# Graph attention on eight cores: a buffer of its own for the dst product, and three of sixteen node blocks in plain fp32 instead of four

### What is the reference?

```python
h = x @ W.T                                   # x: 8192 x 256, W: 256 x 256
src, dst = h @ a1, h @ a2
e = leaky_relu(src[:, None] + dst[None, :], 0.2)
e = where(adj == 0, -9e15, e)                 # adj: 8192 x 8192 int32
h_prime = softmax(e, axis=1) @ h
out = layernorm(x + h_prime)
```

### Which lines change?

`x_dot` takes the dst product from batch 2 on; the first two batches still use `x_work`. Before batch m (m > 2) writes it, VectorE waits for the dots of all earlier batches instead of the `x_lo` of batch m−2. ScalarE's scaling of x now waits for that `x_lo` in the first round too. Blocks at positions 3, 11 and 15 of every sixteen are whole, so 7, 23, 39 and 55 become split.

```diff
-WHOLE = tuple(range(3, BLOCKS, 4))
+WHOLE = tuple(b for b in range(BLOCKS) if b % 16 in (3, 11, 15))
@@
         x_whole = sb("x_whole", [P, WHOLE_SLOTS, F])
+        x_dot = sb("x_dot", [P, QUAD, F])
@@
+        def dot_work(m):
+
+            return work(m) if m < X_SLOTS else x_dot[:, 0:len(batch(m)), :]
@@ x_dst_product
-            if m >= X_SLOTS:
-                wait_x_lo(eng, 0, m - X_SLOTS)
-            ops.tensor_tensor(work(m), x_blocks(m), dst_vec[:, :].unsqueeze(1).broadcast_to([P, len(batch(m)), F]),
+            if m > X_SLOTS:
+                eng.wait_ge(dots_step, m)
+            ops.tensor_tensor(dot_work(m), x_blocks(m), dst_vec[:, :].unsqueeze(1).broadcast_to([P, len(batch(m)), F]),
                               ALU.mult).then_inc(made, 1)
@@ act_dst
-                last = nc.scalar.activation(work(m)[:, k, :], work(m)[:, k, :], ACT.Copy, accum_out=dst[:, b:b + 1])
+                last = nc.scalar.activation(dot_work(m)[:, k, :], dot_work(m)[:, k, :], ACT.Copy,
+                                            accum_out=dst[:, b:b + 1])
@@ act_scale_x
-            elif m >= X_SLOTS:
+            if m >= X_SLOTS:
                 wait_x_lo(act, r, m - X_SLOTS)
```

### Where does the old version spend its time?

One profiled execution on the slowest core, in us unless ns is written; L12 is line 12 of the kernel. 1 busy time (PEld: TensorE's weight loads), 2 busy tenths in 40 slices (PEclk: granted clock), 3 DMA queues, 4 the chain that ended last, 5 costly groups with the idle time before them and its releaser, 6 DMA issues.

```text
span 226.4 us, 2663 instructions; the slowest of 8 cores (224.2 to 226.4 us)
## 1 busy us (share of the span) xinstructions
PE 207.8 (92%) x780; PEld 145.7 (64%) x780; DVE 187.2 (83%) x194; ACT 132.2 (58%) x310; POOL 147.1 (65%) x72
## 2 busy tenths in 40 slices
PE   5677898999999999999999999999999999999940
PEld 3525555576777767676767685858585858587730
DVE  0049999798989898989898989898989999790580
ACT  2059769756666666666666666666666672341460
POOL 0046866787878787777878786969695989900200
PEclk9699999999999999999999999999999999999996
DMA  3999999999999999574755465646554700000023
GB/s 72 215 374 317 323 337 319 336 338 328 321 341 342 319 326 295 203 216 159 194 178 198 173 192 181 194 171 189 172 205 163 203 9 0 3 0 0 0 93 103
DMA packets 14292, 45.84 MB, mean 202 GB/s; under 512 B 1856, under 2 KB 4416, under 8 KB 13376
## 3 DMA queue, kind: packets, MB, share of 16 engines
q1 hardware_dynamic: 14272, 45.62, 62.7%
HBM read 44.57 MB, written 1.05 MB: 201 GB/s over the span
## 4 chain that ended last, share of the span: by engine, by line
PE 78%; DMA 5%; DVE 4%; POOL 4%; SPq 3%; issue 2%; ACT 1%; POOLq 0%
PE acc L725 52%; PE acc L736 24%; DMA x_sb<-x 5%; POOL w_lo L391 4%; SPq L325 2%; DVE res L622 1%; DVE x_work L277 1%; PE sum_ps L774 1%; PE row_ps L774 1%; PE sum_ps L790 1%; DVE bn L650 1%; DVE sum_ps L582 1%; DVE w L551 1%; ACT res L518 0%; ACT w_hi L475 0%
## 5 line engine op out<-in xcount | busy, mean ns | idle before, releaser
L391 POOL TENSOR_TENSOR w_lo<-w,w_hi 128x1024 fp32r<-128x1024 f32 x48 | 114.6, 2395 | 37.0 <-ACT w_hi L475 24.3
L475 ACT CAST w_hi<-w 128x1024 fp32r<-128x1024 f32 x47 | 49.3, 1050 | 59.9 <-DVE w L551 59.9
L551 DVE SCALAR_TENSOR_TENSOR w<-row_ps,node_q,adj_sb 128x1024 f32<-128x1024 f32 x63 | 80.4, 1277 | 1.5 <-PE acc L736 1.5
L585 DVE SCALAR_TENSOR_TENSOR sum_ps<-w,node_v,sum_ps 128x1024 f32<-128x1024 f32 x63 | 80.6, 1279 | 0.1
L725 PE MATMUL acc<-w_hi,x_hi 128*128 128x512 f32 x192 | 57.7, 421 | 1.6 <-ACT w_hi L468 1.4
L736 PE MATMUL acc<-w,x_whole 128*128 128x512 f32 x128 | 57.7, 592 | 0.0
L725 PE MATMUL acc<-w_lo,x_hi 128*128 128x512 f32 x192 | 52.2, 394 | 2.8 <-POOL w_lo L391 2.8
L725 PE MATMUL acc<-w_hi,x_lo 128*128 128x512 f32 x192 | 51.3, 389 | 0.0
L725 PEld LDWEIGHTS acc<-w_hi,x_hi 128*128 128x128 f32 x192 | 35.6, 188 | 17.1 <-issue 11.0
L725 PEld LDWEIGHTS acc<-w_lo,x_hi 128*128 128x128 f32 x192 | 35.5, 188 | 12.6 <-POOL w_lo L391 5.6
L725 PEld LDWEIGHTS acc<-w_hi,x_lo 128*128 128x128 f32 x192 | 36.0, 188 | 7.6
(11 more groups left out here) (56 smaller groups left out, 73.8 us busy)
## 6 DMA issues: line engine op xcount, KB each, us to landing
adj_sb<-adj SPq DMA_DIRECT2D x64, 512.0 KB, 6.2
x_sb<-x SPq DMA_DIRECT2D x7, 1024.0 KB, 15.0
rows_t<-x_rows_t SPq DMA_DIRECT2D x2, 512.0 KB, 9.8
x_sb<-x SPq DMA_DIRECT2D x2, 512.0 KB, 10.1
res<-x_rows SPq DMA_DIRECT2D x1, 1024.0 KB, 22.9
out<-res SPq DMA_DIRECT2D x4, 256.0 KB, 2.3
w_nat<-W SPq DMA_DIRECT2D x1, 256.0 KB, 3.1
w_t<-W_t SPq DMA_DIRECT2D x1, 256.0 KB, 19.7
```

Of the source, the lines that this page charges most:

```text
L391: nc.gpsimd.tensor_tensor(w_lo[:, b % RING, :], w[:, b % RING, :], w_hi[:, b % RING, :].bitcast(F32), ALU.subtract).then_inc(lo_ready, 1)
L475: nc.scalar.copy(w_hi[:, b % RING, :], w[:, b % RING, :]).then_inc(hi_ready, 1)
L551: nc.vector.scalar_tensor_tensor(w[:, b % RING, :], row_ps[:, :], node_q[:, b:b + 1], adj_block(b).bitcast(U32), ALU.max, ALU.min).then_in ...
L585: made = nc.vector.scalar_tensor_tensor(sum_ps[:, :], w[:, b % RING, :], v, sum_ps[:, :], ALU.mult, ALU.add)
```

### How fast was the old version?

| | before |
|---|---|
| time, median of 3 runs | 228.37 us (228.15 to 229.7) |
| profiled execution, its own time | 228.21 us |
| its span on the slowest core (5) | 226.4 us (all cores 224.2 to 226.4) |
| PE busy | 207.8 us, 92% |
| DVE busy | 187.2 us, 83% |
| POOL busy | 147.1 us, 65% |
| ACT busy | 132.2 us, 58% |
| chain that ended last | PE 78%, DMA 5%, DVE 4%, POOL 4% |

### What did the forecast say?

TensorE was taken as the limit from 46.2 us on. The ramp's +2.8 +0.7 −0.2 and −2.1 from blocks 23, 39 and 55 gave +1.2 us: 229.5 us, 8 times in 10 between 227.0 and 231.3.

### What happened to the run time?

Change in run time: +1.9%.

The changed kernel takes 233.09 us (232.71 to 233.74, 4 runs) beside 228.84 us for the kernel before in the same comparison: ratio 1.0191, 95% interval 1.016 to 1.0223, so slower by about 4.3 us. The profiled execution took 232.8 us, its span on the slowest core (4) is 231.0 us, and all cores lie between 227.9 and 231.0.

A forecast was written before the change was run, and what follows sets the result against it.

The forecast's parts named there:

- the early wait: Near 31 us, the product of blocks 12 to 15 waits for the dots of blocks 8 to 11: +2.8 us.
- the two halves of the sum: Ramp: +2.8, +0.7 and −0.2 us; later: −2.1 us from blocks 23, 39 and 55; together +1.2 us.
- the conversion of block 7: In the ramp, split block 7 needs 4.2 us of GpSimd instead of 3.43, so it costs 0.7 us more.
- The step that failed: From 46.2 us on, VectorE waits removed by the separate buffer lie beside a TensorE without gaps and pay nothing.
- each later conversion: Blocks 23, 39 and 55 go from whole (3.43 us) to split (2.72), worth 0.71 us each on TensorE.
- The rival that was named: GpSimd falls behind in runs of seven split blocks, later conversions pay nothing: 231.7 us; slower by over 1% had 0.22.
- The other rival: The ramp absorbs the slip and all four conversions pay: 225.5 us; faster by over 1% had chance 0.13.

### Why the prediction failed: right about the early wait, wrong about who sets the pace later

The kernel went from 228.84 to 233.09 us (ratio 1.0191, interval 1.016 to 1.0223). The forecast was 229.5 with a range to 231.3.

**The main cause of the slowdown** is two costs of nearly the same size, and each was taken away by itself. VectorE's dst product and GpSimd's subtractions, which all read two operands from SBUF, now run at the same time and hold each other up: with the product's second operand taken from PSUM from blocks 16 to 19 on, TensorE's stretch from block 3 to block 63 fell from 180.42 to 177.83 us, 2.6 us. (That kernel multiplies x by another tensor than the dst vector: it measures the cost and does not compute the attention.) And the product of blocks 12 to 15 waits for ScalarE's dots of blocks 8 to 11, since both use the one new buffer: with the earlier of the two products put back into the old buffer as well, the stretch fell on to 175.44, another 2.4 us; that edit alone, without the PSUM operand, brought 2.0 us of the whole time back (ratio 1.0103 instead of 1.0191). With both away the kernel was faster than before (ratio 0.9937, interval 0.9917 to 0.9958).

**Right: the early wait.** The forecast was that the product near 31 us must wait for dots that end near 33.8, and that all of it shows, because GpSimd's low half of block 4 waits for the product and TensorE for that half: 2.8 us. The changed kernel shows VectorE idle for 2.79 us and TensorE for 3.26, where it stood for 0.43 before.

**Right, but only without the hold-ups: the two halves of the sum.** The forecast was +3.3 us in the first blocks and −2.1 from blocks 23, 39 and 55. With the product's operand in PSUM the trace has +3.4 (29.12 us from block 3 to 11, beside 25.70) and −2.2 (148.71 from there to block 63, beside 150.89). The sum was thus that of a kernel in which the late products never meet GpSimd. Within the +3.3 the parts fit less well than their total: with the early product put back as well, the first blocks took 26.74 us, so the early wait was worth 2.4 us where 2.8 was entered, and the rest, the conversion of block 7 among it, 1.0 where 0.5 was. (GpSimd's two instructions for block 7, 1.84 and 2.40 us, less the 3.43 of a whole block make 0.8, not the 0.7 entered, and 228.37 + 1.2 is 229.6, not 229.5; neither matters here.)

**The step that failed** is that the VectorE waits which the buffer removes lie "beside a TensorE that never stops, so they pay nothing", and with it that each later conversion pays its 0.71 us. The sum counted TensorE alone, and put what the product and GpSimd do to each other at nothing. The waits did pay nothing, but they had kept the product off GpSimd's subtractions: in the kernel before, the product came when GpSimd's `x_lo` was done, after a whole block that has no low half, and the next low half waited for the product. Without the wait the products from blocks 16 to 19 on took 1.77 to 2.80 us instead of 1.23. VectorE's sixteen blocks then last 46.49 us, busy all the while, where TensorE would need 45.65:

```profile
57.68 2.75 DVE L282 TENSOR_TENSOR x_dot<-x_sb,dst_vec 128x1024 f32<-128x1024 f32 x1
...
104.17 2.80 DVE L282 TENSOR_TENSOR x_dot<-x_sb,dst_vec 128x1024 f32<-128x1024 f32 x1
```

The four products in it (2.75, 1.78, 2.33 and 1.78 us) take 3.7 us more than four of 1.23, so without the hold-ups VectorE would have stayed under TensorE, at an estimated 42.8. With the buffer alone and every fourth block whole, the products met GpSimd too (1.78 us each from 58 us on), and it cost nothing after block 11: VectorE's sixteen blocks took 44.97 us there, TensorE's 46.43. So VectorE set the pace, and three conversions gave 0.56 us on the traced core instead of 2.1; on the three cores where they gave 2.1, the first blocks lost 6.0 instead of 4.4, and the sum is the same. In the first blocks the low half of block 7 took 3.35 us instead of 2.40, which accounts for most of the rest: +4.4 there instead of +3.3.

**The rival that was named** for the slow side (GpSimd falls behind in the runs of seven split blocks, 231.7 us) had the place partly right and the mechanism wrong: undisturbed, GpSimd's thirteen low halves (2.40 us) and four `x_lo` (three of 1.85, one of 2.41) take 39.2 us of sixteen blocks, against TensorE's 45.65, and the gaps went when only the product's operand moved. The other rival, that the first blocks absorb the slip, is out by the +4.4.

**It could have been read before.** The trace of the kernel before has products that ran beside a low half, in its first blocks:

```profile
25.22 2.40 POOL L391 TENSOR_TENSOR w_lo<-w,w_hi 128x1024 fp32r<-128x1024 f32 x1 [0.31 <-ACT w_hi L475]
...
26.36 2.33 DVE L277 TENSOR_TENSOR x_work<-x_sb,dst_vec 128x1024 f32<-128x1024 f32 x1
```

The product at 26.36 ends at 28.69, 1.07 us after the low half beside it (27.62): 2.33 us instead of 1.21. From 43 us on, every product there starts after a wait for `x_lo`, and takes 1.22 or 1.23 us:

```profile
54.89 1.23 DVE L277 TENSOR_TENSOR x_work<-x_sb,dst_vec 128x1024 f32<-128x1024 f32 x1 [0.71 <-POOL x_lo L284]
...
100.83 1.22 DVE L277 TENSOR_TENSOR x_work<-x_sb,dst_vec 128x1024 f32<-128x1024 f32 x1 [0.73 <-POOL x_lo L284]
```

The wait that the diff took out is what kept the later ones apart: with the buffer alone they took 1.78 us. And from one of these two products to the other, VectorE's order takes 45.9 us with its waits, already more than the 45.65 that the new layout leaves TensorE; whether the change brings it under that hangs on what the products take once the four waits are gone.

The Trainium skill, page "SBUF — State Buffer", section "Who interferes with whom", says that a VectorE instruction with two SBUF inputs contends with a GpSimd instruction that reads SBUF. The traces agree: beside GpSimd's subtractions 1.77 to 2.80 us with both operands in SBUF, 1.21 us with one in PSUM.

**The two halves of the change do not add.** The three-of-sixteen layout alone is 3.5% slower (ratio 1.0348), the buffer alone 1.4% (1.0136), both together 1.9%. With the layout alone the product waits for `x_lo` and then meets the low half of block 7, 23 or 39 (3.32 us); sixteen blocks take VectorE 48.57 us. The buffer lets the product start earlier, which shortens that to 46.49, and costs the early wait.

Left open: the changed kernel's 3.83 us in this stretch leave 0.4 of the measured 4.25; that is within the interval and was not followed. Open too is what GpSimd's own operands contribute, since only the product's second operand was moved.

### What carries over to other kernels?

A semaphore wait that looks idle can be what keeps two engines off each other's operands; before one is taken out, look in the trace for the same instruction run with and without the other engine beside it, and price the change with the longer of the two. When TensorE is made shorter, add up the next engine over the same period, waits and hold-ups included, for a gain ends where the two cross. A single buffer that takes the place of a ring turns the order of its reader into a wait of its writer, and here the start of the kernel, where little is ahead, paid for it.

### What did the runs show of the hardware?

- The hold-up looks like a turn, not a share. A product that met an `x_lo` or a low half already running ended 1.07 to 1.09 us after it (94.70 after 93.63 in the changed kernel; 96.44 after 95.36 with the layout alone), and the GpSimd instruction that ran first kept its length (1.85 and 2.38 us). A low half that came while a product was waiting or running ended 0.95 us late (3.35 instead of 2.40). The Trainium skill, page "SBUF — State Buffer", section "SBUF: two separate sides", calls it an exclusive lock held for the whole instruction; these rows agree with that.
- A multiplication of the same size on VectorE is as fast with an operand in PSUM (1.21 us) as with both in SBUF and GpSimd idle (1.21 to 1.23 us).
- TensorE stood for 3.26 us, and the granted clock of the stretch around that gap, from 34 to 42 us, was 0.81 of full speed (1.00 before the change). So part of it lay at the lower level of 1.2 GHz, and passes of four matmuls behind the gap took 1.69 and 1.91 us instead of 1.07. It cost nothing that shows in the end here, since TensorE still came to block 7 ahead of its low half and waited 1.86 us. The windows of the two kernels over that stretch (its length, busy us of PE, PEld, DVE, ACT and POOL with counts, then PEclk, DMA share and GB/s), before and then after:

```profile
34.00:42.00 8.00, 6.93 (x28) 4.58 (x27) 7.76 (x7) 6.74 (x20) 6.04 (x4) 1.00 0.99 319
```

```profile
34.00:42.00 8.00, 4.74 (x15) 3.47 (x14) 7.20 (x7) 4.64 (x16) 4.74 (x2) 0.81 0.97 323
```
